# Layers 0 and 1 of a graph network: the bins' columns are copied to fixed places by ScalarE

### Which function is being tuned?

```python
h = jnp.maximum(_layernorm(x, axis=-1), 0.0)
x = x + segment_sum(h[src] * edge_weight[:, None], dst)                  # layer 0
h = jnp.maximum(_layernorm(x, axis=-1), 0.0)
x = x + (1 + eps) * h + segment_sum(relu(h[src] + edge_attr_48), dst)    # layer 1
h = jnp.maximum(_layernorm(x, axis=-1), 0.0)
x = x + relu(segment_sum(edge_weight[:, None] * (h @ w)[src], dst) + b)  # layer 2
h = jnp.maximum(_layernorm(x, axis=-1), 0.0)
x = x + ...   # layer 3: two products per relation, a gather by (src, type), a sum by dst
```

### What does the change do?

In layers 0 and 1 ScalarE loads the four offsets of a quad and copies the four bins' columns (4 x 144 bf16 on 125 partitions) into `held_hs`, which holds two quads. It does so for quad t+2 after it has issued the store of quad t. TensorE waits for `hs_held`, loads no offsets, and reads at fixed addresses. Layer 2 is as before.

```diff
-        big = sb("big", [P, HS_W + NCH * 2 * COLS])
+        big = sb("big", [P, HS_W + NCH * 2 * COLS + QUAD * PIECES * D])
...
+        held_hs = big[0:NP, HS_W + NCH * 2 * COLS:HS_W + NCH * 2 * COLS + QUAD * PIECES * D].bitcast(BF16).rearrange(
+            "p (s g k f) -> p s g k f", s=2, g=QUAD, k=PIECES)
...
+                def hold(t, s):
+                    tt = slice(t * QUAD, (t + 1) * QUAD) if isinstance(t, int) else bass.ds(t * QUAD, QUAD)
+                    _, offs = nc.values_load_multi_w_load_instructions(
+                        tileoff[0:1, tt], engines=[act.engine], min_val=0, max_val=(NI - 1) * PIECES * D,
+                        skip_runtime_bounds_check_because="a bin is one of NI")
+                    for g in range(QUAD):
+                        last = nc.scalar.copy(held_hs[:, s % 2, g].rearrange("p k f -> p (k f)"),
+                                              hs[0:NP, bass.ds(offs[g], PIECES * D)])
+                    last.then_inc(hs_held, 1)
+
+                if n < 2:
+                    act.wait_ge(hs_ready, (n + 1) * GROUPS)
+                    hold(0, 0)
+                    hold(1, 1)
+
                 def quad(t, s, i):
...
                     act.wait_ge(z_out, t + (n * NQ + 1))
                     nc.scalar.dma_start(z_w[at(t)].rearrange("t p g f -> (t p) g f"),
                                         zst[:, s, :].rearrange("p (g f) -> p g f", g=QUAD)).then_inc(z_stored[s], 16)
-                quads(act, quad)
+                    if n < 2 and not (isinstance(t, int) and t + 2 >= NQ):
+                        hold(t + 2, s)
+                quads(act, quad, peel_last=n < 2)
...
                     pe.wait_ge(oh_made, t + (n * NQ + 1))
                     need(pe, z_out, t + (n * NQ - 1))
-                    tt = slice(t * QUAD, (t + 1) * QUAD) if isinstance(t, int) else bass.ds(t * QUAD, QUAD)
-                    _, offs = nc.values_load_multi_w_load_instructions(
-                        tileoff[0:1, tt], engines=[pe.engine], min_val=0, max_val=(NI - 1) * PIECES * D,
-                        skip_runtime_bounds_check_because="a bin is one of NI")
+                    if n < 2:
+                        pe.wait_ge(hs_held, t + (n * NQ + 1))
+                    else:
...
+                                piece_k = held_hs[:, s % 2, g, k, :] if n < 2 else hs[0:NP, bass.ds(offs[g] + k * D, D)]
                                 last = T.matmul(ps[:, B_GROUP + 2 * (s % 2) + g // 2, c0:c0 + D], one_hot[:, g, a, :],
-                                                hs[0:NP, bass.ds(offs[g] + k * D, D)], start=(k == 0), stop=(k == PIECES - 1))
+                                                piece_k, start=(k == 0), stop=(k == PIECES - 1))
```

More of the change, by code:

```diff
@@ L119, in chunks, with quads @@
             body((n - 1) * each + q, q, n - 1)
-def quads(eng, body):
+def quads(eng, body, peel_last=False):
     for s in range(DEEP):
         body(s, s, 0)
-    with eng.Fori(1, NQ // DEEP) as i:
+    n = NQ // DEEP
+    with eng.Fori(1, n - 1 if peel_last else n) as i:
         for s in range(DEEP):
             body(i * DEEP + s, s, i)
+    if peel_last:
+        for s in range(DEEP):
+            body((n - 1) * DEEP + s, s, n - 1)
 def at(j, n=1):
@@ L395, in gnn @@
         lo_in = [sem(f"lo_in{s}") for s in range(DEEP)]
+        hs_held = sem("hs_held")
         oh_made, z_made, z_out = sem("oh_made"), sem("z_made"), sem("z_out")
@@ L1379, in quad @@
                     need(pe, z_out, t + (n * NQ - 1))
-                    tt = slice(t * QUAD, (t + 1) * QUAD) if isinstance(t, int) else bass.ds(t * QUAD, QUAD)
-                    _, offs = nc.values_load_multi_w_load_instructions(
-                        tileoff[0:1, tt], engines=[pe.engine], min_val=0, max_val=(NI - 1) * PIECES * D,
-                        skip_runtime_bounds_check_because="a bin is one of NI")
+                    if n < 2:
+                        pe.wait_ge(hs_held, t + (n * NQ + 1))
+                    else:
+                        tt = slice(t * QUAD, (t + 1) * QUAD) if isinstance(t, int) else bass.ds(t * QUAD, QUAD)
+                        _, offs = nc.values_load_multi_w_load_instructions(
+                            tileoff[0:1, tt], engines=[pe.engine], min_val=0, max_val=(NI - 1) * PIECES * D,
+                            skip_runtime_bounds_check_because="a bin is one of NI")
                     one_hot = oh[0:NP, s % 2, :].rearrange("p (g q a) -> p g a q", g=QUAD, a=TILES)
```

### Where does the old version spend its time?

One profiled execution on the slowest core, in us unless ns is written; L12 is line 12 of the kernel. 1 busy time (PEld: TensorE's weight loads), 2 busy tenths in 40 slices (PEclk: granted clock), 3 DMA queues, 4 the chain that ended last, 5 costly groups with the idle time before them and its releaser, 6 DMA issues.

```text
span 12633.5 us, 235064 instructions
## 1 busy us (share of the span) xinstructions
PE 6910.0 (55%) x81729; PEld 6595.0 (52%) x81730; DVE 7249.2 (57%) x7059; ACT 1638.8 (13%) x4432; POOL 8249.5 (65%) x8470
## 2 busy tenths in 40 slices
PE   3544544430177898778997779993222222222223
PEld 3444444420177898777896779993222222222223
DVE  7999999970178888788996448862111111111111
ACT  0000000000022332222222223330000000000000
POOL 5777777777777566775661016626777777777776
PEclk8666666665555899557996569996565556656655
DMA  4222221210188543887775874441111111111111
GB/s 109 83 87 86 83 68 61 65 35 1 55 265 271 154 123 108 255 269 241 231 232 177 232 213 124 123 109 34 20 20 20 20 20 20 20 20 20 20 20 25
DMA packets 1027596, 1306.62 MB, mean 103 GB/s; under 512 B 244302, under 2 KB 829392, under 8 KB 1025007
## 3 DMA queue, kind: packets, MB, share of 16 engines
q0 software_dynamic: 317440, 452.07, 14.8%
q1 hardware_dynamic: 261352, 530.65, 14.5%
q10 hardware_dynamic: 448704, 322.58, 8.1%
HBM read 877.54 MB, written 524.56 MB: 111 GB/s over the span
## 4 chain that ended last, share of the span: by engine, by line
POOL 29%; PE 27%; DVE 23%; issue 18%; DVEq 1%; SPq 1%; DMA 0%; ACT 0%; POOLq 0%; ACTq 0%
POOL ov L728 24%; PE ps L1389 13%; PE ps L1432 12%; POOL zlo L681 4%; DVE ov L965 4%; DVE big L975 3%; DVE ov L1205 3%; DVE ov L963 3%; DVE ov L939 3%; POOL sorted_attr L658 1%; DVE ov L1199 1%; DVE ps L978 1%; DVE ov L957 1%; DVE ov L955 1%; PE ps L1509 1%
## 5 line engine op out<-in xcount | busy, mean ns | idle before, releaser
L728 POOL DMA_INDIRECT ov<-table,idx x3224 | 3045.4, 945 | 1217.0 <-issue 981.8
L1445 PE MATMUL ps<-ov 128*48 128x112 f32 x6448 | 1162.7, 373 | 2876.7 <-DVE ov L1238 2876.7
L711 POOL DMA_INDIRECT ov<-z,idxb x1488 | 1517.7, 1020 | 1810.6 <-issue 1230.3
L1445 PEld LDWEIGHTS ps<-ov 128*48 128x48 f32 x6448 | 1099.4, 191 | 2939.9 <-issue 2939.9
L1389 PE MATMUL ps<-big,ov 125*128 x39168 | 1826.1, 212 | 1271.3 <-DVE ov L1128 722.5
L658 POOL DMA_INDIRECT sorted_attr<-h x2028 | 2003.0, 988 | 662.1 <-issue 617.5
L1389 PEld LDWEIGHTS ps<-big,ov 125*128 125x128 bf16 x39168 | 1700.5, 118 | 1397.0 <-issue 1370.2
L1432 PE MATMUL ps<-ov 128*48 128x112 f32 x23808 | 2342.8, 260 | 124.9 <-DVE ov L1205 124.7
L1432 PEld LDWEIGHTS ps<-ov 128*48 128x48 f32 x23808 | 2277.9, 123 | 189.5 <-ACT ov L820 82.7
L1128 DVE TENSOR_TENSOR ov<-ov,ps 125x2048 bf16<-125x2048 uint8 x544 | 1243.4, 2287 | 944.8 <-DMA ov<-zlo 659.4
L1336 PE MATMUL ps<-ov,big 128*128 128x96 f32 x6448 | 1060.4, 345 | 1277.2 <-DVE ov L981 655.6
(11 more groups left out here) (172 smaller groups left out, 4963.7 us busy)
## 6 DMA issues: line engine op xcount, KB each, us to landing
z<-ov ACTq DMA_DIRECT2D x816, 384.0 KB
ov<-zlo SPq DMA_DIRECT2D x816, 256.0 KB
sorted_attr<-nought SPq DMA_DIRECT2D x124, 768.0 KB
ov<-sorted_attr SPq DMA_DIRECT2D x496, 192.0 KB, 3.6
ov<-table,idx POOLq DMA_INDIRECT x3224, 2.4
h<-in_edge_attr_dram SPq DMA_DIRECT2D x78, 624.0 KB
sorted_attr<-h POOLq DMA_INDIRECT x2028
ov<-in_edge_attr_dram SPq DMA_DIRECT2D x45, 624.0 KB
```

The costliest lines, as they stand in the source:

```text
L711: E_.indirect_dma_start(rows[:, q, u].rearrange("p e f -> p (e f)"), None, z, bass.IndirectOffsetOnAxis(idxb[:, q, u:u + 1], 0)).then_inc( ...
L728: E_.indirect_dma_start(gath[:, b, q, c, :], None, table3, bass.IndirectOffsetOnAxis(idx3[:, b, q * H + c:q * H + c + 1], 0)).then_inc(gat ...
L1445: last = T.matmul(ps[0:D, B_AGG + b, 0:W], gath[:, b, q, c, :], hot3[:, q, c, :], start=(q == 0 and c == 0), stop=(q == 1 and c == H - 1))
```

### How long did it take before?

| | |
|---|---|
| median of 3 runs | 12644.94 us (12641.29 to 12645.55) |
| the profiled execution's own time, and its span | 12635.49 us, 12633.5 us |
| PE busy | 6910.0 us, 55% |
| DVE busy | 7249.2 us, 57% |
| ACT busy | 1638.8 us, 13% |
| POOL busy | 8249.5 us, 65% |
| chain that ended last | POOL 29%, PE 27%, DVE 23%, issue 18% |
| L1389 matmuls of the row stages | x39168, 1826.1 us, mean 212 ns |

### What did the forecast say?

ScalarE was to bound the row stages of layers 0 and 1: 1.34 + 0.65 + 1.1, about 3.07 us a quad against 2.83. Less some overlap, 0.21 x 544 = 115 us added gave 12760 us, range 12600 to 12890.

### Did it help?

About level: a run takes 0.38% less time than it did.

| | before | after |
|---|---|---|
| median | 12643.6 us (6 runs, 12638.06 to 12647.9) | 12594.95 us (6 runs, 12592.47 to 12598.83) |
| ratio after / before | | 0.9962, 95% interval 0.9951 to 0.9973 |
| the profiled execution's own time, and its span | 12635.49, 12633.5 us | 12594.58, 12592.7 us |
| ACT busy | 1638.8 us | 2103.5 us |
| matmuls of the row stages | 1826.1 us | 1737.9 us |

The account below looks back on a forecast made before the run.

Parts of the forecast that it names:

- TensorE with its register loads sets the pace before: Row stages of layers 0 and 1: TensorE limits, 2.28 us of matmuls plus a 0.65 us gap, mostly four register loads.
- Without the loads TensorE and VectorE would alternate at about 2.4 us a quad: Row stages without TensorE's loads: 2.28 us of matmuls and VectorE's 2.29 us alternate, gaining 0.4 us x 544 quads.
- GpSimd's jobs cap the gain at 60 us a layer: Attribute jobs end only 59 us before the row stage, so at most about 60 us a layer, 120 us in all.
- ScalarE becomes the limit: Row stages after the change: ScalarE, idle 1.79 us before its copy, would limit, 0.24 us above 2.83 us a quad.
- ScalarE's series of loads, copies, PSUM copy and store needs 3.07 us a quad: ScalarE's serial work per quad in layers 0 and 1: 1.34, 0.65 and 1.1 us, about 3.07 us.
- The sign of the forecast: Whole kernel: slower, 115 us added; chances 0.70 slower, 0.08 the same, 0.22 faster.
- the four copies: ScalarE's new copies of 144 elements per quad: estimated at 0.27 us each, at least 0.24, so 1.1 us.
- PSUM copy to the end of the store's issue: ScalarE's existing work per quad, from its copy's start to the end of the store's issue: 1.34 us.
- four register loads, to the first copy: Loads moved to ScalarE, per quad: put at TensorE's gap between matmul bursts, 0.65 us.
- The allowance for overlap: ScalarE's queue against its pipeline: a little taken off the 0.24 us excess, leaving 0.21 us a quad.
- The route to the other side: ScalarE loads in 0.3 us, starts copies every 0.2 us: 2.45 us a quad, GpSimd limits, near 12535 us; faster had chance 0.22.

### Why was the prediction wrong?

The cause of what was measured: the change trades one limit for another that lies a little lower. In a quad, one step of a row stage, TensorE runs 48 matmuls and ScalarE copies their result out of PSUM and issues its store. With four register loads and register addresses on TensorE a quad took 2.83 us; with the loads and four copies on ScalarE, ScalarE needs 2.74 us, with matmuls waiting for its copies 214 times in 600 us of layer 0, nearly once a quad. The row stages of layers 0 and 1 shrank by 18.6 and 20.3 us, which is 38.9 of the 40.9 us between the profiled executions (49 us by the medians). Another 144-element copy on ScalarE per quad, which nothing waits for, made the two stages 95 us longer; cutting GpSimd's attribute jobs beside the stages from 26 scatters each to one left the quad of the changed kernel at 2.73 us.

**TensorE with its register loads sets the pace before: right.** With all of ScalarE's new work added, TensorE as before and nobody waiting for ScalarE's copies the kernel took 12634.73 us, where the kernel before took 12634.27. With the loads and register addresses gone from TensorE and nothing put on ScalarE it took 12553.98 us, where the kernel before took 12634.72.

**Without the loads TensorE and VectorE would alternate at about 2.4 us a quad: near in size, wrong in how.** With TensorE freed, nothing on ScalarE and the scatters cut as well, a quad took 2.24 us, and VectorE alone was the limit: it was busy 393.64 of 400 us, and its instructions of 2.29 us follow each other without a gap and overlap a little (four in 8.88 us). TensorE did not hold it up, because its 48 matmuls were quicker too: 1.78 us there, at a granted clock of 0.95. Fixed addresses go with a shorter burst even without a higher clock: 2.08 us in the changed kernel at 0.50 to 0.55, against 2.28 us with register addresses at 0.57 to 0.58.

**GpSimd's jobs cap the gain at 60 us a layer: right in kind, too large in size.** With TensorE freed and nothing put on ScalarE the stages shrank by 37 and 38 us. The 59 us that GpSimd had idled at the end of the stage is not all to be had, because SyncE issues a job's loads ahead of twelve quads' indices and waits for the buffer of the job two before. VectorE stood up to 7.6 us at such places, and the last quads come after the last job.

**ScalarE becomes the limit: right.** Its idle time ahead of the PSUM copy, 1.79 us, is gone in the changed kernel, and the matmuls wait for its copies.

**ScalarE's series of loads, copies, PSUM copy and store needs 3.07 us a quad, which is above 2.83: this is the step that failed.** The sign of the forecast hung on a margin of 0.24 us, and two terms of the sum, the loads and the four copies, were too high, by 0.11 and 0.25 us:

| term | predicted | measured |
|---|---|---|
| PSUM copy to the end of the store's issue | 1.34 us | 0.97 + 0.38 = 1.35 us |
| four register loads, to the first copy | 0.65 us | 0.54 us |
| four copies | 1.1 us | 0.85 us |
| round | 3.07 us | 2.74 us |

The loads were priced at the gap between TensorE's bursts of matmuls, and ScalarE took 0.11 us less for them; what makes the difference is not shown. The copies were priced from a ScalarE row of 48 elements, 0.24 us back to back, taken as a lower bound. It isn't one: that instruction multiplies by a scale read from SBUF, and a plain copy of three times as many elements starts 0.85 / 4 = 0.21 us after the one before, though it lasts 0.308 us. The allowance for overlap, 0.03 us a quad, was small against what these two terms were off.

The Trainium skill, "ScalarE: Activation LUTs", section "What ACT_TABLE_LOAD costs", gives an ACTIVATE with immediate scale and bias 186 ns + 0.833 ns per element, about 93 ns more for each pointer operand, and about 93 ns of overlap back to back. Taken for the plain copy too, that is an estimate of 306 ns lasting and 213 ns apart, for the scaled one 319 ns: the trace agrees, with 308 ns, 0.21 us and 321 ns.

**The route to the other side** was named (ScalarE faster than assumed) but drawn at 2.45 us, so far that GpSimd's jobs would have capped it. What came is between: 2.74 us is below the old limit of 2.83, and the stages of the changed kernel (758.4 and 754.3 us) stay above the 739.6 and 736.6 us that the jobs allowed with TensorE freed.

What is left open: why layer 2's row stage, whose code did not change, took 761.4 us and not 767.2 us (758.0 to 764.0 in six further traces of variants of the changed kernel), and where 5 us went after it; and how much of TensorE's time is the loads and how much the register addresses, since only both together were taken away.

### What carries over to other kernels?

When work moves from a limiting engine to an idle one, the sign of the result is the receiver's whole round against the old limit. Sum that round in the order in which its queue runs it, and if the sum lands as near the old limit as 3.07 to 2.83 us, an error of 0.1 us in each of two or three terms turns the sign. Price a series of short instructions by their distance from start to start, from a row with the same kind of operands, and look at what stands next below the limit that is lifted: here a freed TensorE was worth 81 us, and not the 329 us (168.2 + 160.3) by which the two stages shrank with the scatters out of the way. Look at the order of waits and loads too: with ScalarE's new work in place and TensorE both waiting for it and then doing its own four loads (0.75 us), the kernel took 12704.38 us, and 12634.73 us once the wait was gone. The trace shows the loads behind the wait in a loop over two quads; loads ahead of the wait were not tried.

### What did the runs show of the hardware?

- In the stages, ScalarE copies of 144 bf16 elements on 125 partitions last 308 ns and start 0.21 us apart, with a source address held in a register; the PSUM copy behind them overlaps the last one. A fifth such copy made the round 0.20 us longer.
- Four register loads and the step to the first copy on ScalarE take 0.54 us, from the end of the store's issue.
- In the stage's last four quads, which stand outside the loop with a constant index, ScalarE's round was 2.54 us and not 2.74: the store's issue starts 0.83 us after the PSUM copy (0.97 in the loop), and the first copy 0.47 us after that issue (0.54 in the loop). What the loop's round spends the 0.2 us on was not tested.

```profile
4164.62 0.80 ACT L814 COPY ov<-ps 128x768 f32<-128x768 f32 x1
...
4165.45 0.39 ACTq L817 DMA_DIRECT2D z<-ov  x1
4166.31 0.95 ACT L801 COPY big<-big 125x144 bf16 x4 [0.89 <-ACT ov L814]
...
4167.16 0.80 ACT L814 COPY ov<-ps 128x768 f32<-128x768 f32 x1
```

- 48 TensorE matmuls of 48 columns with fixed addresses took 2.08 us where the granted clock was 0.50 (the 1.2 GHz level throughout), and 1.78 us where it was 0.84 to 0.95; with register addresses 2.28 us at 0.57.
- The clock was granted at 0.50 in layer 0 and 0.55 in layer 1 of the changed kernel's row stages, where TensorE was busy 0.75 of the time, and at 0.95 (nearly the 2.4 GHz level throughout) in 400 us of the run with TensorE freed and the scatters cut, where it was busy 0.81 of the time. What decides between the two was not tested.
- The DMA engines moved 317 GB/s at a share of 0.97 in layer 0's stage at 2.24 us a quad, so the 0.90 of the changed kernel was not their end.
